# Scatter-add by one-hot products: register waits moved from TensorE to VectorE, places fetched a quad ahead, an unread product per quad, a ring of four PSUM banks

### Which function is being tuned?

```
h = jnp.maximum(_layernorm(x, axis=-1), 0.0)
x = x + _L0_gnn_ref(h, node_vec, edge_weight, edge_attr_42, ...)

def _rgcn_layer(x, src, dst, edge_type, w_rel, root, bias):
    N = x.shape[0]
    seg = dst * NUM_REL + edge_type
    xs = x[src]
    sums = jax.ops.segment_sum(xs, seg, num_segments=N * NUM_REL)
    cnt = jax.ops.segment_sum(jnp.ones(seg.shape, x.dtype), seg, num_segments=N * NUM_REL)
    mean = (sums / jnp.maximum(cnt, 1.0)[:, None]).reshape(N, NUM_REL, -1)
    return jnp.einsum('nrd,rdo->no', mean, w_rel) + x @ root + bias

edge_type = jnp.argmax(msg[:, NODE_EMB_DIM:-NODE_EMB_DIM], axis=1).astype(jnp.int32)
h = jax.nn.relu(_rgcn_layer(x, src, dst, edge_type, w_rel1, root1, b1))
return _rgcn_layer(h, src, dst, edge_type, w_rel2, root2, b2)
```

### What was edited?

DVE takes over the two register loads and waits of each unit, ahead of that unit's first one-hot matrices; PE then waits only for `hot`. PE loads the places of quad q + 1 after the second product of quad q, instead of ahead of quad q + 1. After each quad PE issues one bf16 product of 128x128 by 128x256 into bank 5, which nothing reads. The scatter uses banks 0 to 3 in turn instead of all eight.

```diff
--- before.py
+++ after.py
@@ -46,7 +46,7 @@
 FREE = 4
 O_RING = 12
 X_RING = 5
-RING = 8
+RING = 4
 SORT_RING = 8
 SORT_W = 340
 BIG = float(1 << 16)
@@ -254,8 +254,8 @@
         mv = sb("mv", [P, 4, K, 2])
         sd, rs, nm = sb("sd", [P, 4, K]), sb("rs", [P, 4, K]), sb("nm", [P, 4, K])
 
-        sums = ctx.enter_context(nc.psum_tensor("sums", [P, RING * HC], F32))
-        bank = [sums[:, q * HC:(q + 1) * HC] for q in range(RING)]
+        sums = ctx.enter_context(nc.psum_tensor("sums", [P, 8 * HC], F32))
+        bank = [sums[:, q * HC:(q + 1) * HC] for q in range(8)]
         Td, Md, G = bank[0:2], bank[2:4], bank[4:8]
 
         S = {}
@@ -263,7 +263,7 @@
                      "s_v s_t sort_mm src_ready src_pre_ready placed place_out place_rows place_T place_ready "
                      "tops_in tops_T chained carried count_made count_out count_rows sel_made sel_mm near_made "
                      "ends_T count_mm tables rels_made last_in "
-                     "mean centred shifted negated std par run_in bits dve_own pool_own act_own pe_ticks pool_ticks act_ticks").split():
+                     "mean centred shifted negated std par run_in bits dve_own pool_own act_own dve_ticks pool_ticks act_ticks").split():
             S[name] = sem(name)
         for name, n in (("x_in", X_RING), ("T", 2), ("hT", 2), ("M", 2), ("evac", 2), ("o_st", 3),
                         ("e1_in", 4), ("e2_in", 4), ("p_st", 4), ("back1", 2), ("x2_in", 3), ("p2_in", 2),
@@ -985,6 +985,16 @@
 
             def one_hots(layer, q):
 
+
+                if q % 3 == 0:
+                    u = q // 3 if layer == 0 else UNITS - 1 - q // 3
+                    need, clear = ((need_up, clear_up), (need_down, clear_down))[layer]
+                    groups = dve.value_load(need[0:1, u:u + 1], min_val=1, max_val=AG)
+                    fours = dve.value_load(clear[0:1, u:u + 1], min_val=1, max_val=BANKS)
+                    dve.wait_ge(S["ready"][layer], groups)
+                    alone(dve, S["dve_ticks"])
+                    dve.wait_ge(S["clear"][layer], fours)
+                    alone(dve, S["dve_ticks"])
                 wait(dve, S["added"][layer], q - 2)
                 for k, b, step in quad_steps(layer, q):
                     ins = V.tensor_scalar(one_hot[:, b, :], n_no[:, :], near[:, step:step + 1], inv[:, step:step + 1],
@@ -1288,31 +1298,34 @@
                 ins.then_inc(S["bits"], 1)
 
 
-            def adds(layer, q):
+            def places_of(layer, q):
+
                 sq = q if layer == 0 else QUADS - 1 - q
-                if q % 3 == 0:
-                    u = q // 3 if layer == 0 else UNITS - 1 - q // 3
-                    need, clear = ((need_up, clear_up), (need_down, clear_down))[layer]
-                    groups = pe.value_load(need[0:1, u:u + 1], min_val=1, max_val=AG)
-                    fours = pe.value_load(clear[0:1, u:u + 1], min_val=1, max_val=BANKS)
-                    pe.wait_ge(S["ready"][layer], groups)
-                    alone(pe, S["pe_ticks"])
-                    pe.wait_ge(S["clear"][layer], fours)
-                    alone(pe, S["pe_ticks"])
                 _, at = nc.values_load_multi_w_load_instructions(
                     step_at[0:1, 4 * sq:4 * sq + 4, :].rearrange("p s v -> p (s v)"), engines=[mybir.EngineType.PE],
-                    min_val=0, max_val=(4 * RING - 1) * C, skip_runtime_bounds_check_because="places modulo 32")
-                pe.wait_ge(S["hot"][layer], q + 1)
-                for k, b, step in quad_steps(layer, q):
-                    v = 2 * (step % 4)
-                    ins = T.matmul(sums[:, bass.ds(at[v + 1], C)], one_hot[:, b, :], eg_flat[:, bass.ds(at[v], C)],
-                                   start=False, stop=False, skip_group_check=True)
-                ins.then_inc(S["added"][layer], 1)
+                    min_val=0, max_val=31 * C, skip_runtime_bounds_check_because="places modulo 32")
+                return at
+
+            def adds(layer):
+
+                after = places_of(layer, 0)
+                for q in range(QUADS):
+                    at = after
+                    pe.wait_ge(S["hot"][layer], q + 1)
+                    for n, (k, b, step) in enumerate(quad_steps(layer, q)):
+                        v = 2 * (step % 4)
+                        ins = T.matmul(sums[:, bass.ds(at[v + 1], C)], one_hot[:, b, :], eg_flat[:, bass.ds(at[v], C)],
+                                       start=False, stop=False, skip_group_check=True)
+                        if n == 1 and q + 1 < QUADS:
+                            after = places_of(layer, q + 1)
+                    ins.then_inc(S["added"][layer], 1)
+
+                    ones_bf = ident[:, :].bitcast(BF16)
+                    T.matmul(bank[5][:, 0:2 * P], ones_bf[:, 0:P], ones_bf, start=True, stop=True)
 
             pe.wait_ge(S["tables"], 1)
             added_to("hT", "evac", len(ITEMS1))
-            for q in range(QUADS):
-                adds(0, q)
+            adds(0)
             pe.wait_ge(S["summed"][0], BANKS)
 
 
@@ -1346,8 +1359,7 @@
                 times2(n)
 
             added_to("hT2", "evac2", len(ITEMS2))
-            for q in range(QUADS):
-                adds(1, q)
+            adds(1)
 
 
 _NAMES = {"x": "x", "src": "src", "dst": "dst", "attr": "edge_attr_42",
```

### What does the profiler show before the change?

The page is one execution under the profiler, slowest core; times in us unless marked ns, Lnnn a source line. Parts: engine busy times, 40 slices in busy tenths (PEclk is TensorE's granted clock), DMA queues, the critical chain, the costliest instruction groups (busy, mean ns, idle before and its releaser), DMA issues.

```text
span 1824.9 us, 25553 instructions
## 1 busy us (share of the span) xinstructions
PE 1188.8 (65%) x6406; PEld 1036.1 (57%) x6406; DVE 895.4 (49%) x3216; ACT 710.1 (39%) x1773; POOL 824.4 (45%) x810
## 2 busy tenths in 40 slices
PE   0696677778866555665665888877656555655555
PEld 0465567777755444554554788777555554554554
DVE  7998998777533333333332555544333333333332
ACT  0696679999822222222221333322222222222221
POOL 0307877771543333333411777775264433333310
PEclk9997889999956666556556999988855555555555
DMA  7004657754333433222212666899354433222222
GB/s 189 1 3 121 188 178 238 216 181 135 101 113 117 144 116 118 73 87 80 78 68 87 187 190 203 279 296 293 122 147 120 143 115 95 74 85 72 77 63 58
DMA packets 211308, 239.58 MB, mean 131 GB/s; under 512 B 19119, under 2 KB 173161, under 8 KB 210921
## 3 DMA queue, kind: packets, MB, share of 16 engines
q1 hardware_dynamic: 185832, 185.99, 32.2%
q0 software_dynamic: 25344, 51.96, 10.3%
HBM read 139.20 MB, written 98.68 MB: 130 GB/s over the span
## 4 chain that ended last, share of the span: by engine, by line
PE 35%; issue 16%; POOL 8%; DVE 5%; DMA 4%; ACT 4%; SPq 0%; ACTq 0%; DVEq 0%; POOLq 0%
PE sums L1308 32%; POOL eg L567 8%; DVE one_hot L990 5%; DMA xr<-pre 4%; PE sums L1187 2%; ACT sums L1111 2%; ACT acc L1121 2%; PE sums L1173 1%; PE sums L1287 0%; DVE outr L1020 0%; DMA eg<-pre,src_pre 0%; SPq L370 0%; DMA pre<-acc 0%; SPq L484 0%; DMA eg<-slots,place 0%
## 5 line engine op out<-in xcount | busy, mean ns | idle before, releaser
L1308 PE MATMUL sums<-eg,one_hot 128*128 x2344 | 584.0, 428 | 419.9 <-issue 273.5
L1308 PEld LDWEIGHTS sums<-eg,one_hot 128*128 128x128 f32 x2344 | 503.2, 317 | 501.8 <-issue 501.8
L990 DVE TENSOR_SCALAR one_hot<-n_no,near,inv 128x128 f32<-128x128 f32 x1172 | 329.3, 351 | 681.4 <-PE sums L1308 681.4
L567 POOL DMA_INDIRECT eg<-slots,place x392 | 373.3, 952 | 616.7 <-PE sums L1308 418.2
L1187 PE MATMUL sums<-w_all,dT 128*128 128x128 f32 (+1 forms) x2400 | 368.9, 308 | 89.9 <-ACT outr L1069 39.5
L1121 ACT ACTIVATE acc<-sums 128x512 f32<-128x512 f32 x196 | 117.0, 597 | 751.6 <-PE sums L1308 751.6
L1187 PEld LDWEIGHTS sums<-w_all,dT 128*128 128x128 f32 x2400 | 333.4, 207 | 122.0 <-issue 108.5
L567 POOL DMA_INDIRECT eg<-in_x,src_all x200 | 224.0, 1120 | 134.4 <-DVE src_all L743 71.3
L567 POOL DMA_INDIRECT eg<-pre,src_pre x200 | 207.8, 1039 | 128.0 <-DMA pre<-acc 67.3
L1141 ACT ACTIVATE dT<-sums,b1c 128x512 f32<-128x512 f32 x150 | 95.8, 684 | 205.6 <-PE sums L1173 205.4
L1111 ACT ACTIVATE sums<-acc 128x512 f32<-128x512 f32 x196 | 116.7, 600 | 41.7 <-PE sums L1287 14.5
(11 more groups left out here) (198 smaller groups left out, 750.6 us busy)
## 6 DMA issues: line engine op xcount, KB each, us to landing
xr<-in_x SPq DMA_DIRECT2D x96, 512.0 KB, 5.1
slots<-outr SPq DMA_DIRECT2D x52, 512.0 KB, 3.3
pre<-acc SPq DMA_DIRECT2D x49, 512.0 KB, 2.8
out_rows<-acc SPq DMA_DIRECT2D x48, 512.0 KB, 3.3
pre<-outr SPq DMA_DIRECT2D x19, 512.0 KB, 3.5
acc<-pre SPq DMA_DIRECT2D x19, 512.0 KB, 4.0
xr<-pre SPq DMA_DIRECT2D x19, 512.0 KB, 8.1
spill<-outr SPq DMA_DIRECT2D x19, 512.0 KB, 3.9
```

Source lines behind the costliest of these rows:

```text
L567: pool.indirect_dma_start(eg[:, e % 4, k, :], None, table, bass.IndirectOffsetOnAxis(ap=rows[:, K * e + k:K * e + k + 1], axis=0)).then_in ...
L990: ins = V.tensor_scalar(one_hot[:, b, :], n_no[:, :], near[:, step:step + 1], inv[:, step:step + 1], ALU.is_equal, ALU.mult)
L1308: ins = T.matmul(sums[:, bass.ds(at[v + 1], C)], one_hot[:, b, :], eg_flat[:, bass.ds(at[v], C)], start=False, stop=False, skip_group_chec ...
```

### What were the times without the change?

| | |
|---|---|
| time before, median of 3 | 1821.54 us (1819.78 to 1828.23) |
| profiled execution, its own time | 1826.61 us |
| its span in the profile | 1824.9 us |
| PE busy | 1188.8 us (65%) |
| DVE busy | 895.4 us (49%) |
| ACT busy | 710.1 us (39%) |
| POOL busy | 824.4 us (45%) |
| L1308, products of the scatter stretches | 584.0 us busy, x2344, idle before 419.9 us |
| L1121 and L1111, ACT copies of a bank out and in | x196 of 597 ns, x196 of 600 ns |
| L990, four one-hot matrices of a quad in the timeline | 1.11 us |
| mean granted TensorE clock, 1.0 is 2.4 GHz | 0.718 |

### What was expected?

PE was taken to bound the scatter stretches, through its products and sequencing gaps. Savings of 190 us at the slow clock (1635 us) or 395 us at the high (1427 us) were mixed into 1535 us, range 1425 to 1660.

### Did it help?

Change in run time: -6.6%.

The changed kernel takes 1702.11 us (median of 3, 1701.29 to 1705.15) against 1821.54 us; the ratio is 0.934, 95% interval 0.930 to 0.938.

What follows compares the result with a forecast made beforehand.

Steps and rivals of the forecast that it cites:

- The gaps are PE's own sequencing.: Scatter stretches: PE's sequencing, not DVE, causes the gaps of about 2.1, 0.5 and 1.6 us, 4 us of a 10.1 us unit.
- The clock will rise, and at its high level a unit takes 3 x (1.15 + 0.78 + 0.1) = 6.1 us; the forecast is a mixture of the two levels.: Scatter stretches: a busier PE is granted a higher clock; at the high level 395 us saved, 1427 us.
- At the slow clock a unit takes 3 x (2.07 + 0.45 + 0.2) = 8.2 us, so 190 us are saved and 1635 us remain.: Scatter stretches: passes, gap and added product per quad; 98 units each save 1.9 us, giving 1635 us.
- the third quad's gap of 1.6 us: Scatter units before the change: PE's idle gap at one quad, listed beside gaps of about 2.1 and 0.5 us.
- The 0.2 us for the product: Scatter quads: estimated cost of the added bf16 product, 0.2 us each, from the 0.26 us of a pass.
- With four banks the clear comes late, some 4 us idle in every unit, about 1900 us.: Scatter units: clear, loads and a one_hot come in series, some 4 us idle, about 1900 us; slower given chance 0.04.

### Why was the prediction wrong in its size?

The main cause of the gain is that PE's instruction sequence lost two register loads and two waits in each of 98 units (a unit is three quads, a quad four products). It shows when that alone is done to the kernel before: 1677.07 us against 1826.06 us on the same chip. Where PE needed 2.26 us between two loads of places at a unit's start, it then needs about 0.6 us. The prediction named this cause and the direction. It forecast 1535 us, and the kernel took 1702.11 us: 119 us saved instead of 287.

- **The gaps are PE's own sequencing.** Right, and not followed up. The sequencer's rows give the pace outright: loading the eight places of a quad takes 1.92 us and the rest 0.61 us, 2.53 us a quad. The products (2.07 us at the lower clock, 1.15 us at the higher) run beside that and are shorter. With the places packed into four 32-bit values the load took 0.33 us and the kernel 1383.96 us, with products, banks and waits as in the change.
- **The clock will rise, and at its high level a unit takes 3 x (1.15 + 0.78 + 0.1) = 6.1 us; the forecast is a mixture of the two levels.** This is the step that failed, and it cost the most: 100 of the 167 us between 1535 and 1702 us. It added a gap to the products as though the gap were fixed; the gap is what the sequence leaves over. After the change a quad took 2.52 us in the median with its products at the lower clock and 2.51 us at the higher. The granted clock did rise, to 0.63 and 0.65; without the added product it was 0.55 and 0.58, the time 1708.06 us, not to be told apart. The warning stood in the rows of before: at the higher clock the gap ahead of a quad was 0.78 us, at the lower 0.46 us. And the 0.78 us was read as the gap of the higher clock, though the quad ahead of it, in PE's timeline before the change, still ran in part at the lower one (1.86 us, between 1.15 at the higher and 2.07 at the lower):

```profile
637.88 1.86 PE L1308 MATMUL sums<-eg,one_hot 128*128 x8 [0.45 <-issue]
```

From this quad's start to that of the next, at 640.52, it is 2.64 us, not the 1.15 + 0.78 = 1.93 us of the sum. Nor did the clock follow PE's busy share, as the prediction had it: in the first scatter stretch 68% busy went with a clock of 0.63 after the change, and 69% with 0.94 once the places were packed into four 32-bit values.

- **At the slow clock a unit takes 3 x (2.07 + 0.45 + 0.2) = 8.2 us, so 190 us are saved and 1635 us remain.** Nearer, but the third quad's gap of 1.6 us was let go without a reason. It is a long load of places, once in a unit before and after, 0.9 us over the normal: 98 x 0.9 = 88 us that stayed. The 0.2 us for the product was charged, but taking the product out changed nothing: 98 x 3 x 0.2 = 59 us too much.
- **With four banks the clear comes late, some 4 us idle in every unit, about 1900 us.** The mechanism is real and was priced only as the slower case, not in the likely one. With eight banks and no product the kernel takes 1663.55 us, with four 1708.06 us: the four banks give back 44.5 us, all in the first scatter stretch, where PE waits about 1 us a unit rather than 4. In the second DVE waits for the clear as well, 33 times in the changed kernel, but at most 3.5 us against 7.1 in the first, and PE hardly feels it; why it comes sooner there was not tested. With these terms the slow-clock sum comes to 1635 + 88 - 59 + 44.5 = 1708 us, near the measured 1702.11.
- **Places fetched ahead.** Not costed at all. Added to the move alone, with eight banks and no product in both kernels, it is worth 13.5 us (1677.07 to 1663.55 us), which the shorter long loads account for.

Per unit the account closes. Before: 3 x 2.53 + 1.65 for counts and waits + 0.9 for the long load = 10.1 us, measured 10.14. After, in the first stretch: 7.6 + 0.8 for the long load + 1.0 of waiting for DVE = 9.4 us, measured 9.34; in the second: 7.6 + 1.0 for the long load + 0.1 of waiting = 8.7 us, measured 8.69.

What stays open: why one load in a unit is long. The long loads coincide with the 512 KB stores that leave `acc` once in a unit: in the changed kernel the queue of these transfers fills 62% of the 16 DMA engines' time during the long loads and 4% during the others. No run took the stores away.

### What carries over to other kernels?

When an engine idles with "issue" behind it, look at its sequencer's own rows, register loads above all, before costing its work: a period that stayed the same at two clocks was here the sequence, and neither a faster clock nor the added product moved it. Move or narrow the loads first; ask of anything bundled with the move, like a smaller ring of banks, what it costs alone, since the move alone was 25 us better than the whole change on the ratio to before (0.920 against 0.934). A product added to hold the clock was worth nothing here, where the products did not set the pace; taking it out is the test.

### What did the runs show of the hardware that was not expected?

- A register load on PE from SBUF depends on the width of the values more than on their number: one 32-bit value 0.31 us, four 0.33 us, eight 0.59 us, but eight 16-bit values 1.92 us. The Trainium skill's page "Runtime: NRT & Kernel Launch", section "Instruction fetch mechanics", gives about 200 ns a register for a register load, in a passage on the loads that the runtime adds. For these loads from SBUF the runs show 0.24 us a value with 16 bits, near that figure, and 0.08 and 0.07 us a value with four and eight of 32 bits, far below it; the measurement decides. In the 16-bit load every second value also lies off a 4-byte boundary; whether that or the width itself costs was not tested.
- One added bf16 product in each 2.5 us raised the granted clock of the scatter stretches from 0.55 and 0.58 to 0.63 and 0.65, and the time did not follow.
